# Depthwise convolution moved from VectorE to TensorE, and the second FFN matmul interleaved with the first, in an attention and FFN layer on eight cores

## The edit

The convolution becomes three matmuls a chunk: a preparation stage writes 96 diagonal matrices of the taps behind the w1 chunks in DRAM, each w1 load brings them along (11 blocks of 128x128 a chunk, not 8), and TensorE accumulates the three shifted products of the scaled chunk, now bf16, into the bank from which it came. ScalarE's SiLU reads that bank, adds the bias and writes bf16. Maximum and minimum run on bf16. The rounding moves from GpSimd and ScalarE to two VectorE operations a chunk. The second matmul of tile t-1 is emitted between the w1 chunks of tile t, two groups of it for every two chunks, and its weight loads go out on SyncE's queue behind that of w1. Only the second matmul of the last tile stands alone. The order of the w1 matmuls changes too: both column halves follow one another on the same weights.

```diff
--- before.py
+++ after.py
...
-    t_w1t = nc.dram_tensor("w1t_s", [32, 8, 128, 128], BF16, kind="Internal").ap()
+    t_w1t = nc.dram_tensor("w1t_s", [32, 11, 128, 128], BF16, kind="Internal").ap()
...
+    with nc.sbuf_tensor("p_dg", [128, 32 * 384], BF16) as dstg:
+        ve_dg = 0
+        for hc in range(32):
+            for j in range(3):
+                ve_dg = ve.inc(r.vector.tensor_scalar(
+                    dstg[:, hc * 384 + j * 128:hc * 384 + (j + 1) * 128],
+                    ident_f32[:, :],
+                    cw_t[:, j * 32 + hc:j * 32 + hc + 1], 0.0,
+                    ALU.mult, ALU.add))
+        r.wait(r.gpsimd, ve, ve_dg)
+        for j in range(3):
+            dw.inc(r.gpsimd.dma_start(
+                out=t_w1t[:, 8 + j].rearrange("hc p f -> p hc f"),
+                in_=dstg.rearrange("p (hc j f) -> p hc j f", hc=32, j=3)
+                [:, :, j, :]), 16)
...
-            Hb = es_c.enter_context(
-                nc.sbuf_tensor(f"c_H{s}", [128, 32 * 514], F32))
+            Hbq = es_c.enter_context(
+                nc.sbuf_tensor(f"c_H{s}", [128, 32 * 514], BF16))
+            Hb2 = es_c.enter_context(
+                nc.sbuf_tensor(f"c_H2{s}", [128, 32 * 512], BF16))
             G1sb = es_c.enter_context(
                 nc.sbuf_tensor(f"c_g1b{s}", [128, 514], F32))
             w1b = es_c.enter_context(
-                nc.sbuf_tensor(f"c_w1b{s}", [128, 2 * 2048], BF16))
+                nc.sbuf_tensor(f"c_w1b{s}", [128, 2 * 2816], BF16))
...
             mxt = es_c.enter_context(
-                nc.sbuf_tensor(f"c_mx{s}", [128, 2 * 512], F32))
+                nc.sbuf_tensor(f"c_mx{s}", [128, 2 * 512], BF16))
             mxn = es_c.enter_context(
-                nc.sbuf_tensor(f"c_mn{s}", [128, 2 * 512], F32))
+                nc.sbuf_tensor(f"c_mn{s}", [128, 2 * 512], BF16))
...
-                    for jp in range(2):
-                        for j in (2 * jp, 2 * jp + 1):
-                            hc = hc0 + j
-                            ve.inc(r.vector.tensor_scalar(
-                                ct2[:, (j % 2) * 512:(j % 2 + 1) * 512],
-                                Hb[:, hc * 514 + 1:hc * 514 + 513],
-                                cw_t[:, 32 + hc:33 + hc], cb_t[:, hc:hc + 1],
-                                ALU.mult, ALU.add))
...
-            def emit_hq(t, hg):
...
-                    sc_hqr[k % 8] = sc.inc(r.scalar.activation(
-                        hqg[:, hc * 512:(hc + 1) * 512],
-                        slot[:, ko:ko + 512], AF.Identity,
-                        bias=nmagic_bc[:, 0:1]))
-
+            def emit_w2_sub(t, half, glob):
+                vp = 0 if half == 0 else 2
+                wb2 = glob % 2
+                g2c = 2 * glob
+                r.wait(r.sync, tn, w2b_cons[wb2])
+                dlw = dw2[wb2].inc(r.sync.dma_start(
+                    out=w2b[:, wb2 * 2048:(wb2 + 1) * 2048].rearrange(
+                        "p (l m) -> p l m", l=2),
+                    in_=t_w2t[g2c:g2c + 2].rearrange("l p m -> p l m")), 16)
+                if glob == 0:
                     r.wait(r.tensor, ve, ve_ev)
...
-                    glob = gw * 4 + sub
-                    r.wait(r.scalar, tn, w2b_cons[wb2])
-                    dlw = dw2[wb2].inc(r.scalar.dma_start(
...
+                r.wait(r.tensor, ve, ve_hq[2 * glob + 1])
+                r.wait(r.tensor, dw2[wb2], dlw)
+                for l in range(2):
+                    hl2 = g2c + l
+                    mv = w2b[:, (wb2 * 2 + l) * 1024:
+                             (wb2 * 2 + l + 1) * 1024]
+                    first = (glob == 0 and l == 0)
+                    last = (glob == 15 and l == 1)
+                    for v in (vp, vp + 1):
...
+                        tn.inc(r.tensor.matmul(
+                w2b_cons[wb2] = tn.v
...
-            sil_done = {}
-            hq_done = {}
-            for t in range(NCT + 1):
-                if t < NCT:
-                    emit_g1_w1_conv(t)
-                    sil_done[t] = sc_sil[31]
-                    emit_chain(t)
-                if t >= 1:
-                    for part in range(8):
-                        emit_w2_part(t - 1, part)
-                if t < NCT:
-                    for hg in range(4):
-                        emit_hq(t, hg)
-                    sc.inc(r.scalar.drain())
-                    hq_done[t] = sc_hqr[7]
+            def emit_conv_silu(t, hc):
+                par = hc % 2
+                gpair = hc // 2
+                dbase = ((gpair % 2) * 2 + (hc % 2)) * 1408 + 1024
+                r.wait(r.tensor, ve, ve_h[hc])
+                for j in range(3):
+                    tn.inc(r.tensor.matmul(
+                        hps[:, par * 1024:par * 1024 + 512],
+                        w1b[:, dbase + j * 128:dbase + (j + 1) * 128],
+                        Hbq[:, hc * 514 + j:hc * 514 + j + 512],
+                        start=(j == 0), stop=(j == 2)))
+                tn_cv[hc] = tn.v
+                r.wait(r.scalar, tn, tn_cv[hc])
+                r.wait(r.scalar, ve, ve_hq[hc])
+                sc_sil[hc] = sc.inc(r.scalar.activation(
+                    Hb2[:, hc * 512:(hc + 1) * 512],
+                    hps[:, par * 1024:par * 1024 + 512],
+                    AF.Silu, bias=cb_t[:, hc:hc + 1]))
+
+            def emit_mx(gq):
+                r.wait(r.vector, sc, sc_sil[4 * gq + 3])
+                for j in range(4):
+                    c = 4 * gq + j
+                    ja = (j % 2) * 512
+                    hsl = Hb2[:, c * 512:(c + 1) * 512]
+                    if j == 2:
+                        ve.inc(r.vector.drain())
+                    if gq == 0 and j < 2:
+                        ve.inc(r.vector.tensor_copy(mxt[:, ja:ja + 512], hsl))
+                        ve.inc(r.vector.tensor_copy(mxn[:, ja:ja + 512], hsl))
+                    else:
+                        ve.inc(r.vector.tensor_tensor(
+                            mxt[:, ja:ja + 512], mxt[:, ja:ja + 512],
+                            hsl, ALU.max))
+                        ve.inc(r.vector.tensor_tensor(
+                            mxn[:, ja:ja + 512], mxn[:, ja:ja + 512],
+                            hsl, ALU.min))
+                ve.inc(r.vector.drain())
+
+            def emit_hq_batch(t, c0):
+                r.wait(r.vector, sc, sc_sil[c0 + 3])
+                for pair in range(2):
+                    for k in range(2):
+                        c = c0 + 2 * pair + k
+                        ve.inc(r.vector.tensor_mul(
+                            ct1[:, k * 512:(k + 1) * 512],
+                            Hb2[:, c * 512:(c + 1) * 512], S2sb[:, :]))
+                    ve.inc(r.vector.drain())
+                    for k in range(2):
+                        c = c0 + 2 * pair + k
+                        ve_hq[c] = ve.inc(r.vector.tensor_scalar(
+                            hqg[:, c * 512:(c + 1) * 512],
+                            ct1[:, k * 512:(k + 1) * 512],
+                            MAGIC, -MAGIC, ALU.add, ALU.add))
+                    ve.inc(r.vector.drain())
+
+            def emit_g1_w1_conv(t, w2t=None):
+                nonlocal ve_g1, ve_mx
+                r.wait(r.tensor, ve, ve_h[30])
+                r.wait(r.tensor, sc, sc_sil[30])
...
+
+                def w1_chunk(hc, wb):
+                    par = hc % 2
+                    if t > 0 or hc >= 2:
+                        r.wait(r.tensor, sc, sc_sil[(hc - 2) % 32])
+                    if t > 0 and hc == 1:
+                        r.wait(r.tensor, ve, st_ch[t - 1])
+                    lbase = (wb * 2 + (hc % 2)) * 1408
+                    for fc in range(8):
+                        wsl = w1b[:, lbase + fc * 128:lbase + (fc + 1) * 128]
+                        tn.inc(r.tensor.matmul(
+                            hps[:, par * 1024:par * 1024 + 257], wsl,
+                            xq2[:, fc * SP2 + t * 512:
+                                fc * SP2 + t * 512 + 257],
+                            start=(fc == 0), stop=(fc == 7)))
+                        tn.inc(r.tensor.matmul(
+                            hps[:, par * 1024 + 512:par * 1024 + 769], wsl,
+                            xq2[:, fc * SP2 + t * 512 + 257:
+                                fc * SP2 + t * 512 + 514],
+                            start=(fc == 0), stop=(fc == 7)))
+                    tn_h = tn.v
+                    r.wait(r.vector, tn, tn_h)
+                    ve_h[hc] = ve.inc(r.vector.tensor_mul(
+                        Hbq[:, hc * 514:hc * 514 + 514].rearrange(
+                            "p (b c) -> p b c", b=2),
+                        bass.AP(hps[:, :].tensor, par * 1024,
+                                [[2048, 128], [512, 2], [1, 257]]),
+                        G1sb.rearrange("p (b c) -> p b c", b=2)))
+
+                for g in range(16):
+                    wb = g % 2
+                    if t > 0 or g >= 2:
```

(247 more changed lines are left out.)

## The computation

```python
x = x + attn(layernorm(x))           # 16 heads of 64, causal
x = x + ffn(layernorm(x))

def ffn(x):                          # w1 [4096,1024], w2 [1024,4096]
    h = bit_linear(x, w1)            # int8-like activations, ternary weights
    h = depthwise_conv1d(h.transpose(0, 2, 1), conv_w, conv_b)  # 3 taps
    h = silu(h.transpose(0, 2, 1))
    return bit_linear(h, w2)

def bit_linear(x, w):
    xq = act_quant(x)                # per token: round(x * 127 / max|x|)
    wq = weight_quant(w)             # clip(round(w / mean|w|), -1, 1)
    return einsum('bsd,hd->bsh', xq, wq)
```

## Baseline

| | before |
|---|---|
| median of 3 runs | 6853.83 us (6845.75 to 6862.2) |
| profiled execution | 6845.61 us |
| span of its slowest core | 6844.1 us (cores 6800.1 to 6844.1) |
| TensorE matmul busy | 3141.6 us, 46% |
| TensorE weight load busy | 1502.3 us, 22% |
| VectorE busy | 1973.0 us, 29% |
| ScalarE busy | 1343.2 us, 20% |
| GpSimd busy | 347.0 us, 5% |
| mean DMA | 56 GB/s |

### Its profile

One profiled execution on the slowest core, in us unless ns is written; L12 is line 12 of the kernel. 1 busy time (PEld: TensorE's weight loads), 2 busy tenths in 40 slices (PEclk: granted clock), 3 DMA queues, 4 the chain that ended last, 5 costly groups with the idle time before them and its releaser, 6 DMA issues. The chain is left out here.

```text
span 6844.1 us, 47565 instructions; the slowest of 8 cores (6800.1 to 6844.1 us)
## 1 busy us (share of the span) xinstructions
PE 3141.6 (46%) x16296; PEld 1502.3 (22%) x16296; DVE 1973.0 (29%) x3955; ACT 1343.2 (20%) x1600; POOL 347.0 (5%) x324
## 2 busy tenths in 40 slices
PE   0011464677533454444434464677543454444434
PEld 0001121333222312213111121333222312213111
DVE  1123212322364603405100212322464603406100
ACT  0222011355303102012020011355303003011020
POOL 0000000000002002011020000000002002010020
PEclk9999986555566766657656796555566766667656
DMA  6644200000011122121212200000011121221212
GB/s 145 193 132 162 77 16 19 13 13 13 7 31 28 43 86 52 52 83 43 71 58 86 80 13 19 13 13 13 7 32 30 43 89 47 58 77 43 74 59 89
DMA packets 468652, 380.79 MB, mean 56 GB/s; under 512 B 340290, under 2 KB 373186, under 8 KB 466372
## 3 DMA queue, kind: packets, MB, share of 16 engines
q1 hardware_dynamic: 387524, 201.57, 10.9%
q10 hardware_dynamic: 69632, 134.23, 5.9%
q0 software_dynamic: 11264, 41.95, 1.8%
HBM read 335.77 MB, written 41.94 MB: 55 GB/s over the span
## 5 line engine op out<-in xcount | busy, mean ns | idle before, releaser
L80 PE MATMUL c_op<-c_w2b,c_hq 128*128 128x512 bf16 x2048 | 826.2, 582 | 935.4 <-DMA c_w2b<-w2t_s 879.9
L80 PE MATMUL c_hp<-c_xq,c_w1b 128*128 128x257 bf16 x4096 | 718.7, 358 | 798.0 <-DVE c_H L80 493.8
L80 ACT ACTIVATE b_pt<-b_lp,b_cb 128x1024 bf16<-128x1024 f32 (+3 forms) x640 | 622.3, 986 | 615.5 <-PE b_lp L80 396.7
L80 PEld LDWEIGHTS c_hp<-c_xq,c_w1b 128*128 128x128 bf16 x4096 | 515.0, 128 | 1000.2 <-issue 828.5
L80 PEld LDWEIGHTS c_op<-c_w2b,c_hq 128*128 128x128 bf16 x2048 | 259.5, 134 | 1505.6 <-issue 1478.7
L80 DVE SCALAR_TENSOR_TENSOR c_obf<-c_op,c_g,x 128x512 f32<-128x512 f32 x64 | 45.1, 746 | 1751.1 <-PE c_op L80 1692.1
L80 PE MATMUL b_av<-V,b_pt 128*128 128x65 bf16 x5120 | 382.2, 240 | 325.1 <-DVE b_pt L80 226.2
L80 ACT ACTIVATE c_t<-c_t,c_mg 128x512 f32<-128x512 f32 x256 | 182.8, 714 | 1421.6 <-POOL c_t L80 1415.8
L80 POOL TENSOR_TENSOR c_t<-c_H,c_ss 128x512 f32<-128x512 f32 x256 | 301.0, 1178 | 2998.4 <-DVEq L80 2911.0
L80 PEld LDWEIGHTS b_av<-V,b_pt 128*128 128x128 bf16 x5120 | 294.8, 125 | 620.4 <-issue 620.4
L80 PE MATMUL b_lp<-Q,K 64*128 64x512 bf16 x1280 | 373.0, 600 | 11.0 <-DVE x L80 9.3
(11 more groups left out here) (119 smaller groups left out, 2375.3 us busy)
## 6 DMA issues: line engine op xcount, KB each, us to landing
c_w2b<-w2t_s ACTq DMA_DIRECT2D x256, 512.0 KB, 3.7
c_w1b<-w1t_s SPq DMA_DIRECT2D x128, 512.0 KB, 4.1
wp_stw<-w SPq DMA_DIRECT2D x8, 4096.0 KB
wq_stw<-w SPq DMA_DIRECT2D x16, 2048.0 KB, 9.2
a_xt<-x SPq DMA_DIRECT2D x32, 512.0 KB, 3.7
b_xr<-x SPq DMA_DIRECT2D x32, 512.0 KB, 3.6
out<-c_obf POOLq DMA_DIRECT2D x32, 512.0 KB, 2.9
wq_s<-p_wbf POOLq DMA_DIRECT2D x16, 512.0 KB, 7.2
```

The costliest lines, as they stand in the source:

```text
L80: h = getattr(eng, en["name"])(*en["args"], **en["kwargs"])
```

## On the chip

The kernel now needs 16.6% less time.

| | before | after |
|---|---|---|
| median | 6848.61 us (8 runs) | 5715.91 us (8 runs, 5708.01 to 5721.25) |
| ratio | | 0.8344, 95% interval 0.8334 to 0.8353 |
| span of the slowest core | 6844.1 us | 5706.5 us |
| TensorE matmul busy | 3141.6 us, 46% | 2982.4 us, 52% |
| VectorE busy | 1973.0 us, 29% | 1649.8 us, 29% |

The two FFN matmuls and their loads on the page after, against the earlier trace rows; the third matmul row is the convolution, which is new.

A forecast was written before the change was run, and what follows sets the result against it. Exposed w2 loads and VectorE bound the FFN's two stages. New terms 874, 230, 120 and 120 us make 1344 us a sequence, 476 less; twice that is 952, less 50 for diagonals: 5950 us, range 5700 to 6270.

The forecast's parts named there:

- the w2 loads are hidden, the w1 load stays bare at about 5 us: FFN weight loads: w2 loads (880 us of TensorE waiting) get hidden; the w1 load stays exposed, about 5 us, 128 times.
- the reading of the 880 us: FFN w2 stage before: TensorE stands 880 us waiting for exposed weight loads, against 826 us busy.
- VectorE bound the w1 stage, so taking the convolution off it helps: FFN w1 stage before: VectorE ended 494 us of TensorE's idle time; convolution and rounding leave the engines that held it.
- the 18.2 us of a mixed pair: Two w1 chunks with w2 groups: 19.4 us with load at old rates, 18.2 with better clock; 48 a sequence, 874 us.
- Pairs with w1 alone: Pairs of chunks without w2 work: 14.4 us each, 16 a sequence, 230 us.
- the end of a mixed tile: Tile ends with their scale chains: four a sequence at 30 us, 120 us.
- the last tile's w2 groups with their outputs: The w2 groups of a sequence's last tile: 3.7 us each, 120 us.
- The diagonals: Making the diagonal matrices for the convolution costs some 50 us, once.
- The way to the other side, TensorE and VectorE running one after the other: Coupled in-order queues run serially: a mixed pair costs 28.4 us, the time is 6930 us; chance of slower 0.03.
- the 9 to 12 us of the forecast: VectorE's work in a pair of chunks: 9 to 12 us, so it should not bind.

## Looking back

### Why it became faster, and where the forecast held and failed

**The main cause is that TensorE no longer stands still for the w2 weights.** Before, three of four loads of 512 KB could go out only when the matmuls just ahead were done. TensorE waited 756 us for them (192 waits of 3.9 us) and ran the w2 matmuls for 826 us; after the change it was 60 us and 519 us. One added line in the kernel before, which alternates the buffer with every group, took the time to 0.8825 of before (6028 us) with convolution, rounding and stages untouched: 11.8 of the change's 16.6 per cent. With the w2 groups also put between the w1 chunks it was 0.8500 (5808 us), 15.0 of the 16.6. Convolution on TensorE and rounding on VectorE alone, with three of four w2 loads bare as before, took 6867 us in a single run, against 6829 us: no gain. The last 1.6 per cent are these two parts on top of the others, together with a finer interleaving (two w2 groups after every two chunks, not four after four). In which order the parts are added matters: interleaving was worth 220 us without convolution and rounding moved and 319 us with it (6035 us to 5716 us; the kernel before took 6829 us beside the first of these and 6849 us beside the second).

**The step "the w2 loads are hidden, the w1 load stays bare at about 5 us" held.** The w2 wait fell by 820 us; the w1 wait became 702 us over 125 waits, 5.6 us each. Only the reading of the 880 us was off: 124 of the 820 us were two waits for the rounding of a sequence's last tile, which ended with a w2 load because that load stood behind the rounding in ScalarE's queue. With the loads alone ahead, these two waits stayed, at about 62 us each.

**The step "VectorE bound the w1 stage, so taking the convolution off it helps" was right that TensorE waited there and wrong about for what, and about the worth.** Of the 494 us, 220 were six waits of 35 to 37 us in which VectorE itself stood waiting for ScalarE's rounding of the tile before. The rest, and 133 us more behind the maximum, were VectorE's own work, but they overlapped the w1 load: the wait for that was 164 us and became 702 us. A pair of chunks without w2 work costs 13.6 us after the change, 2.1 us of it convolution matmuls, and 10.5 us before. Taking one of two waits that run side by side away leaves the other.

**The mis-sized term was the 18.2 us of a mixed pair (two w1 chunks with two w2 groups between them); it measured 16.4 us, and 96 pairs make 173 us of it.** The forecast took 14.4 us of matmuls at the mean rates before, 5 us for the load, and let a better clock give 1.2 us back. Measured were 10.5 us of matmuls and 5.9 us of load: the matmuls were set 2.7 us too high and the load 0.9 us too low, and the two errors partly cancel. A w2 group of 8 matmuls took 3.57 us before, at a granted clock of 0.50, and 1.89 us after. The same matmuls were busy for 314 us less with the one added line, whose w2 stage had a clock of 1.00 where groups followed one another in 2.9 us. So a wait of 3.7 us in front of a short burst cost twice: its own length, and the lower clock for the work behind it. The page "TensorE: Matmul & The Clock Gate" of the Trainium skill, section "HAM oscillation — how this bites in real kernels", tells of a kernel that waits for a load before each short burst of matmuls and finds the lower clock at the start of every burst. The traces here agree, with 0.50 over 15 us of the w2 stage before and in the first 2.8 us behind a w1 wait after the change.

**The other terms held.** Pairs with w1 alone took 13.6 us (14.4 forecast, a figure without a working: the forecast's own rates give 5.6 + 2.4 + 5 = 13.0), the end of a mixed tile 32 to 33 us (30), the last tile's w2 groups with their outputs about 110 us (120). The diagonals delay the FFN by 31 us (50). So one sequence's FFN took 1226 us, not 1344. Saved were about 1133 us, 904 forecast; the time lies at the lower edge of the range.

**The way to the other side, TensorE and VectorE running one after the other, did not come.** TensorE's wait for VectorE's scaled chunks fell from 494 to 0.6 us, and with the w1 load ahead too a pair took 8.4 us, so the coupled queues did not bind at 16.4 us. VectorE was busy for 4.6 us of a mixed pair (73.8 us over the 16 pairs of a tile), half of the 9 to 12 us of the forecast.

**What bounds the FFN of the changed kernel is the w1 load, which waits for all earlier matmuls.** With that load made to wait only for the last matmul that reads its buffer, the time was 0.7234 of before (4961 us). The first 16 w1 matmuls of a pair went from 3.6 to 1.95 us, so of the 8 us between a mixed pair of 16.4 us and one of 8.4 us in which nothing waits, 5.9 are the wait and most of the rest is the clock.

Open: the last 1.6 per cent were not split between convolution, rounding and the finer interleaving, and the interleaving was not tried with only one of the two moved. The new order of the w1 matmuls was not tried alone; the shortest of them took 270 ns before and after.

### What to carry to other kernels

Before moving work to another engine, look at which buffer index a load waits on: a pair of buffers that alternates too rarely is a single buffer, and here one line was worth more than two thirds of a large rewrite. Cost a removed wait at its own length plus what the clock gives back, and read that from the durations: the w2 matmuls before had a median of 631 ns against a minimum of 376 ns for one shape, so most of them ran at the lower level. Where two waits end at the same instruction, ask what the second is before counting on the first. And look at the longest wait of a row before trusting its name: 124 of the 880 us "for the w2 load" were two waits for rounding that stood ahead of the load in the same queue.

### What the runs showed of the hardware

In the changed kernel the lower clock followed a wait of 5.9 us although the burst before it was over 10 us long: the 2.8 us after it were granted 0.50, the stretch behind them 0.92. Gaps of 0.4 to 1.5 us between bursts of 1.89 us (the w2 stage with its loads ahead) left the clock at 1.00 over 18 us, where gaps of 3.7 us between bursts of 3.57 us, in the kernel before, went with 0.50 over 15 us. With the w1 load ahead too, all eight cores ran bf16 matmuls for 92 to 99% of one and the same 20 us stretch, and each was granted 1.00 in it. Maximum and minimum of 512 elements took VectorE 421 and 419 ns in bf16, against 688 and 684 ns in f32.
